# Four small moves in a four-layer kernel: merged load, shared clearing, bias in pieces, early table load

## The edit

The block of loads is gone: a `Start` object issues the same transfers in the first normalisation's block, with one semaphore for each quarter of x, and VectorE's moments and TensorE's transposes wait for what they need. VectorE clears the first half of `v` ahead of the moments; GpSimd clears the second half, then `mt`. The bias of the local attention is added tile by tile, in 16 instructions, from the event `top` of item 4 on. In the causal stage ScalarE runs one exponential of one column first, and makes the high part of chunk 1 after the raw copies of chunk 2.

```diff
-def load_stage(nc, M, args):
...
+class Start:
+    def __init__(self, nc, M, ctx, args):
+        self.nc, self.M, self.args = nc, M, args
+        self.x_in = [ctx.enter_context(nc.semaphore(f"ld_x_in{c}")) for c in range(NC)]
+        self.ident_in = ctx.enter_context(nc.semaphore("ld_ident_in"))
+    def load(self, sp):
...
+        for c in range(NC):
+            sp.dma_start(M.X[:, c * TPC:(c + 1) * TPC, :], x_v[:, c * TPC:(c + 1) * TPC, :]).then_inc(self.x_in[c], 16)
+        sp.dma_start(M.identF[:, :], args["identF"]).then_inc(self.ident_in, 16)
+        sp.dma_start(M.identH[:, :], args["identH"]).then_inc(self.ident_in, 16)
+        sp.dma_start(M.ln[:, :], args["ln"]).then_inc(self.ident_in, 16)
...
+def moments(nc, link, src, stats, t1, t2, mean, var, start=None):
     for t in range(NT):
+        if start and t % TPC == 0:
+            link.eng.wait_ge(start.x_in[t // TPC], 16)
         last = nc.vector.bn_stats(stats[:, t, :], src[:, t, :])
...
 def norm_stage(nc, M, name, src, dst, dstT, subtract_mean=True, weight=None, loads=(), loaded=None,
-               clear=()):
+               clear=(), wipe=(), start=None):
...
         def _(sp):
+            if start:
+                start.load(sp)
             for to, what in loads:
                 sp.dma_start(to, what).then_inc(loaded, 16)
...
         def _(dve):
+            link = Chain(dve, wiped)
+            for to, value in wipe:
+                link(nc.vector.memset(to, value))
             vector(dve)
...
         def _(pe):
+            if start:
+                pe.wait_ge(start.ident_in, 48)
...
-             clear=((mt[:, :, :, :, :], 0.0), (v[:, :, :, :], 0.0), (v[:, :, :, HD:HD + 1], 1.0)))
+             clear=((v[:, NLT // 2:, :, :], 0.0), (v[:, NLT // 2:, :, HD:HD + 1], 1.0), (mt[:, :, :, :, :], 0.0)),
+             wipe=((v[:, 0:NLT // 2, :, :], 0.0), (v[:, 0:NLT // 2, :, HD:HD + 1], 1.0)))
...
                 pool.wait_ge(w_in, 16 * len(loads))
-                nc.gpsimd.tensor_tensor(M.X[:, :, :], M.X[:, :, :], bo[:, :].unsqueeze(1).broadcast_to([P, NT, C]),
-                                        ALU.add).then_inc(biased, 1)
+                pool.wait_ge(read, AT["top", NG, 0] + 1)
+                for t in range(NT):
+                    last = nc.gpsimd.tensor_tensor(M.X[:, t, :], M.X[:, t, :], bo[:, :], ALU.add)
+                last.then_inc(biased, 1)
...
             def _(act):
+                act.wait_ge(w_in, 16 * len(loads))
+                nc.scalar.activation(o[:, 0, 0:1], sixteen[:, 0:1], ACT.Exp)
                 high_act(act, 0)
...
                         raw_act(act, c, m)
                         u = upto
-                high_act(act, 1)
+                        if c == 2 and m == 1:
+                            high_act(act, 1)
```

More of the change, by code:

```diff
@@ L51, in spread @@
     return ap.unsqueeze(2).broadcast_to([ap.shape[0], ap.shape[1], n])
-def load_stage(nc, M, args):
-    with ExitStack() as ctx:
-        loaded = ctx.enter_context(nc.semaphore("ld_loaded"))
-        block = ctx.enter_context(nc.Block())
-        x_v = args["x"].rearrange("o (t p) c -> p (o t) c", p=P)
[L61 to L71, removed]
+class Start:
[4 more added lines that the diff above has]
+    def load(self, sp):
+        M, args = self.M, self.args
+        x_v = args["x"].rearrange("o (t p) c -> p (o t) c", p=P)
+        for c in range(NC):
[4 more added lines that the diff above has]
+def moments(nc, link, src, stats, t1, t2, mean, var, start=None):
     for t in range(NT):
+        if start and t % TPC == 0:
+            link.eng.wait_ge(start.x_in[t // TPC], 16)
         last = nc.vector.bn_stats(stats[:, t, :], src[:, t, :])
@@ L84, in moments, with norm_rows @@
     return nc.vector.tensor_scalar(var[:, :], var[:, :], LN_EPS, None, ALU.add)
-def norm_rows(nc, M, ctx, name, src, dst, subtract_mean):
+def norm_rows(nc, M, ctx, name, src, dst, subtract_mean, start=None):
     def sb(n, shape, dt=F32):
@@ L101, in vector @@
         link = Chain(dve, step)
-        last = moments(nc, link, src, stats, t1, t2, mean, var)
+        last = moments(nc, link, src, stats, t1, t2, mean, var, start)
         if subtract_mean:
@@ L207, in norm_stage @@
 def norm_stage(nc, M, name, src, dst, dstT, subtract_mean=True, weight=None, loads=(), loaded=None,
-               clear=()):
+               clear=(), wipe=(), start=None):
     with ExitStack() as ctx:
-        vector, scalar, done = norm_rows(nc, M, ctx, name, src, dst, subtract_mean)
+        vector, scalar, done = norm_rows(nc, M, ctx, name, src, dst, subtract_mean, start)
+        wiped = ctx.enter_context(nc.semaphore(name + "wiped"))
         turned = ctx.enter_context(nc.semaphore(name + "turned"))
@@ L2152, in build @@
         M.ps = ctx.enter_context(nc.psum_tensor("ps", [P, 8, CH], F32))
-        load_stage(nc, M, args)
+        start = Start(nc, M, ctx, args)
         if stages >= 1:
-            local_attention(nc, M, args, partial(norm_stage, nc, M, "n0_", M.X, M.xn, M.xT))
+            local_attention(nc, M, args, partial(norm_stage, nc, M, "n0_", M.X, M.xn, M.xT, start=start))
         if stages >= 2:
```

## The computation

```python
x = x + local_attention(layernorm(x))     # 16 heads of 8, windows of 32 queries, 64 keys
x = x + fp4_ffn(layernorm(x))             # block-quantised gate/up/down, 352 hidden
x = x + cosine_attention(layernorm(x))    # 16 heads of 64, all 2048 keys
x = x + rmsnorm_block(layernorm(x))       # causal grouped-query attention (softmax over
                                          # earlier keys), then a mixture of 8 experts
```

## Where the time went without the edit

| what | value |
|---|---|
| time, median of 3 runs | 2123.95 us (2102.89 to 2129.25) |
| profiled execution: time, span | 2129.09 us, 2127.3 us |
| PE / PEld busy | 1882.9 us (89%) / 738.2 us (35%) |
| DVE busy | 1641.8 us (77%) |
| ACT busy | 1183.5 us (56%) |
| POOL busy | 348.8 us (16%) |
| mean granted TensorE clock | 0.894 of full speed |
| load of x, 4 transfers of 256 KB | 3.6 us from issue to landing (median) |

### Its profile

One profiled execution on the slowest core, in us unless ns is written; L12 is line 12 of the kernel. 1 busy time (PEld: TensorE's weight loads), 2 busy tenths in 40 slices (PEclk: granted clock), 3 DMA queues, 4 the chain that ended last, 5 costly groups with the idle time before them and its releaser, 6 DMA issues. The chain is left out here.

```text
span 2127.3 us, 34123 instructions
## 1 busy us (share of the span) xinstructions
PE 1882.9 (89%) x13234; PEld 738.2 (35%) x13234; DVE 1641.8 (77%) x2652; ACT 1183.5 (56%) x1617; POOL 348.8 (16%) x210
## 2 busy tenths in 40 slices
PE   5997455899999999999999999978999889996998
PEld 2564342333333333333333333223222222233665
DVE  6555976898888878888888888876787897884666
ACT  2322115776676767767667676544454676774322
POOL 3000002321323213232132321004100000000110
PEclk9776667999999999999999999987565797998999
DMA  1000001000000000000000000010000000000000
GB/s 53 2 2 12 0 1 41 1 1 1 1 1 1 1 1 1 1 1 1 1 1 1 1 1 1 1 49 20 1 1 1 1 2 1 1 2 3 16 23 28
DMA packets 11009, 14.80 MB, mean 7 GB/s; under 512 B 2016, under 2 KB 8928, under 8 KB 10336
## 3 DMA queue, kind: packets, MB, share of 16 engines
q1 hardware_dynamic: 10848, 12.61, 1.9%
HBM read 11.56 MB, written 1.05 MB: 6 GB/s over the span
## 5 line engine op out<-in xcount | busy, mean ns | idle before, releaser
L1242 DVE TENSOR_TENSOR ca_acc<-ca_acc,ca_prob 128x1024 f32<-128x1024 f32 x480 | 651.4, 1357 | 84.5 <-ACT ca_prob L1195 54.7
L1195 ACT ACTIVATE ca_prob<-ps,ca_shift 128x1024 f32<-128x1024 f32 x512 | 542.0, 1110 | 152.1 <-PE ps L1136 152.1
L1146 PE MATMUL ps<-ca_prob,ca_v 128*64 128x512 f32 x2048 | 496.3, 605 | 0.0
L1779 ACT ACTIVATE gq_prob<-ps 128x1024 f32<-128x1024 f32 (+3 forms) x320 | 272.6, 896 | 161.0 <-PE ps L1750 87.4
L1128 PE MATMUL ps<-ca_qhh,ca_kT 128*128 128x512 f16 x1024 | 270.7, 383 | 20.4 <-ACT ca_prob L1195 15.2
L1683 DVE TENSOR_REDUCE gq_part<-ps 128x1 f32<-128x512 f32 x384 | 241.5, 684 | 54.5 <-PE ps L1628 52.5
L1628 PE MATMUL ps<-gq_k,gq_qall 32*128 32x512 f16 (+3 forms) x640 | 205.0, 421 | 31.8 <-DVE gq_part L1683 21.1
L1146 PEld LDWEIGHTS ps<-ca_prob,ca_v 128*64 128x64 f32 x2048 | 124.5, 136 | 256.5 <-issue 255.5
L1082 POOL TENSOR_TENSOR ca_rnorm<-ca_norm,ca_minus_half 128x16 f32<-128x16 f32 x32 | 115.2, 3600 | 536.0 <-DVE ca_norm L1054 536.0
L1770 PE MATMUL ps<-gq_prob,gq_v 128*32 128x512 f32 (+3 forms) x1280 | 190.6, 675 | 0.4 <-ACT gq_o L1785 0.4
L1136 PE MATMUL ps<-ca_qlo,ca_kT 64*128 64x512 f16 x1024 | 156.4, 384 | 0.0
(11 more groups left out here) (273 smaller groups left out, 2375.6 us busy)
## 6 DMA issues: line engine op xcount, KB each, us to landing
ex_wgu<-in_mx_wgu SPq DMA_DIRECT2D x8, 256.0 KB, 2.6
ca_w<-in_ca_w SPq DMA_DIRECT2D x1, 1536.0 KB, 5.9
la_masks<-in_la_masks SPq DMA_DIRECT2D x1, 1040.0 KB, 5.0
x<-in_x SPq DMA_DIRECT2D x4, 256.0 KB, 3.6
gq_cos<-in_gq_cos SPq DMA_DIRECT2D x1, 1024.0 KB, 6.2
gq_sin<-in_gq_sin SPq DMA_DIRECT2D x1, 1024.0 KB, 7.1
ex_wd<-in_mx_wd SPq DMA_DIRECT2D x8, 128.0 KB, 2.7
out<-x SPq DMA_DIRECT2D x4, 256.0 KB, 2.4
```

The source lines that it names most:

```text
L1146: last = nc.tensor.matmul(psO[c % 2][j * DH:(j + 1) * DH, :], v[n % 2][:, kt, j * DH:(j + 1) * DH], prob[:, G % HELD, j, :], start=(kt == ...
L1195: nc.scalar.activation(prob[:, G % HELD, :, :], psS[G % 2], ACT.Exp, bias=shift[:, 0:1], scale=1.0 / (K_UP * Q_UP)).then_inc(probs, 1)
L1242: nc.vector.tensor_tensor(a, a, prob[:, G % HELD, :, :], ALU.add).then_inc(added, 1)
L1779: nc.scalar.activation(prob[:, S % HELD, :, a:CH], psS[S % 2][:, :, a:CH], ACT.Exp, scale=SC).then_inc(probs, 1)
```

## On the chip

Change in run time: -1.0%.

The changed kernel took 2101.67 us (median of 4 runs, 2095.47 to 2104.79) against 2125.55 us for the kernel before beside it (4 runs): ratio 0.9897, 95% interval 0.9857 to 0.9937. In ten later runs it took 2105.85 us against 2122.9 us (24 runs of before on the same chip): 0.992, interval 0.9883 to 0.9957. Runs over 1.5% above the fastest of their kernel, all at a mean granted clock of 0.890 or less, are left out of these and all later medians, counts and comparisons: four of the kernel before, and of the experiments six of the ten runs with the early table load alone and one with the early high part alone.

The account below looks back on a forecast made before the run. The prediction took the kernel as bound by TensorE and VectorE, with the change acting at two serial places: 2124 - 7 (start) - 2 (causal stage) = 2115 us, 2098 to 2129 in 8 of 10 cases; within 2%: 0.95.

Parts of the forecast that it names:

- Sum, 9 us: Whole kernel: 7 us won at the start and 2 in the causal stage, from 2124 to 2115 us.
- Start, 7 us: Load, moments, scaling, transposes: halved clearing ends VectorE's hold, about 8 us, or 3 if the clearings take turns; 7 taken.
- the 1.3 in the sum: At the start: VectorE's moments run to about 9.5 us instead of 10.8, beside 6.9 us from the hold.
- whether the two clearings hold each other: At the start: if VectorE's and GpSimd's clearings take turns, about 5 us more, and 3 us of gain stay.
- Bias, 0: Local attention's bias on GpSimd: off the path before and after, pieces done well ahead of the first need; 0 us.
- Causal stage, 2 us: GpSimd's 7.51 us wait for chunk 1's high part should go; the 1.28 us table load was partly covered; 2 us.
- the clock was set as unchanged in the sum: Whole kernel: 2124 - 7 - 2 = 2115 us holds no term for a changed TensorE clock.
- the way to a slower kernel: Causal stage's start: clock 0.60 instead of 0.76 costs 12 us; with lesser gains and bias costing VectorE 4.5, about 2137 us.

## Review

### Why the prediction was right in its sum and short of the measured gain

The kernel gained 23.9 us (ratio 0.9897, interval 0.9857 to 0.9937) where 9 were forecast; its 2101.67 us lie inside the forecast range of 2098 to 2129, near its lower end. The gain has two causes. The local attention begins 7.2 us earlier, because VectorE's hold of 7.06 us behind GpSimd's clearing is gone; at equal clock (runs of the same mean granted TensorE clock set side by side) this is worth 8 to 10 us, and it is the part that was forecast. The rest, some 15 us in the first four runs and 7 in ten later ones, is a higher mean granted clock: 0.904 to 0.909 in the first four runs, while the kernel before had a median of 0.897 to 0.898 on three chips. The runs tie it to one move: with ScalarE's high part of chunk 1 early, 41 of 52 runs had a clock of 0.904 or more, without it 19 of 104. With both causal moves undone the changed kernel took 2116.6 us against 2105.9, 10.7 more, and at equal clock nothing; with the table load alone undone it took 2105.9.

- **Sum, 9 us: right at equal clock, in part by terms that cancel.** Ten runs of the changed kernel lie 8.9 ± 1.4 us below the kernel before on the same chip, at equal clock. But the start gave somewhat more than its 7 us, and the causal stage none of its 2.
- **Start, 7 us: right, on the low side.** VectorE's hold of 7.06 us fell to 0.17, 6.9 of it as forecast. The moments began 0.45 us earlier instead of the 1.3 in the sum, since VectorE's clearing began only at 1.98 us; the local attention began 7.24 us earlier. The forecast left open whether the two clearings hold each other: they ran side by side. In whole runs at equal clock the merged load and the shared clearing alone won 8.0 ± 1.4 us, and the changed kernel with the causal moves undone 9.8 ± 1.4; their plain medians won only 2.8 and 6.3, at a clock 0.003 lower. With the start delayed again by 8.8 us the changed kernel was level with the kernel before at equal clock (+0.5 ± 1.5).
- **Bias, 0: right.** Alone it was worth +0.5 ± 1.4 us at equal clock (its plain median was 6.7 us longer, at a clock 0.004 lower). Its pieces take 6.64 us on GpSimd instead of 4.52.
- **Causal stage, 2 us: seen in the trace, not in whole runs.** The forecast took TensorE's wait of 1.63 us for GpSimd off the path. It is gone, but about half of it came back: two small VectorE instructions were held beside GpSimd's rotation, and TensorE waited 1.23 us behind them instead of 0.46. The third tile of shifted queries comes 2.0 us earlier after the stage's start. In whole runs at equal clock the two moves alone won nothing (+2.3 ± 1.5 us); their worth is the clock. The table load, moved away from the first exponential, gave nothing: undone alone, the kernel stayed at 2105.9 us.
- **The step that failed: the clock was set as unchanged in the sum,** and entered only as the way to a slower kernel (the denser start of the causal stage drawing 0.60, 12 us lost). Such shifts of some 10 us are real, but here the sign was the other one. The changed kernel had a mean clock 0.005 higher than the kernel before on the same chip (means 0.9043 and 0.8989), worth about 7 us at the measured 1.34 us per 0.001: 8.9 + 7.2 = 16 of the 17 us between those medians. The first four runs, at 0.904 to 0.909, were better still, and their 23.9 us hold some luck.
- **What stays open** is how the earlier high part raises the clock. It changes only the order of one ScalarE instruction in the causal stage, and no other reordering at that place was run. That TensorE's shorter wait keeps the clock up was argued and not shown, and the traces speak against it in that form: with the early high part the clock fell to 0.50 about 30 us into the stage as well. Where it differs is pointed to by the traces and not proved: the sixth row maximum of the causal stage came 149.8 to 150.4 us after its start in six executions with the early high part, and after 149.9 to 162.9 us in five without. The 10 us that the two first profiles differ in the local attention are not the change's: the same instructions from the same start took 161.6 us there in one execution and 181.6 in another.

The Trainium skill's page "TensorE: Matmul & The Clock Gate", section "Part 1: The HAM clock gate", says that the window in which TensorE's activity is watched runs freely and is not reset when a kernel starts, so that one kernel has a different number of slow matmuls at its start from run to run. The trace has such a difference between runs of the same instructions, by the 161.6 and 181.6 us above, but in the middle of a kernel; no run here shows that the window is its cause. The page puts the penalty of that ramp at the start under 1% of a typical kernel's span. The effect here is another and larger one: the granted clock falls and rises all through the kernel, and the unchanged kernel ran from 2102.7 to 2131.6 us with it on one chip, 1.4%.

### What to carry to other kernels

Where TensorE is busy but its granted clock moves between half and full, compare times at equal clock before a gain or loss of under 2% is put down to an edit; one profiled execution of each kernel will show stages that differ by chance. Small instructions that take microseconds on VectorE beside a long GpSimd instruction are a hold, and cutting the GpSimd work out of that moment gave the whole hold back here; but look where the GpSimd work goes, since it can hold the next small instructions there. A reordering can be worth more through the clock than the wait that it takes away, and only many runs show it.

### What the runs showed of the hardware

- A VectorE instruction on 16 columns was held for 7.06 us until GpSimd's clearing had ended, while the moments just before it, and later a clearing on VectorE itself (4.75 us beside GpSimd's 5.25), were not held. The hold is thus a matter of the instruction, and not of any work at the same time. With the chunk's high part early, GpSimd's rotation came to stand beside two such small instructions: they took 0.53 and 0.67 us instead of 0.20 and 0.23. The Trainium skill's page "SBUF — State Buffer", section "SBUF: two separate sides", says that VectorE and GpSimd share one pair of ports as an exclusive lock, held for a whole instruction, which only some kinds of VectorE instruction need; the trace agrees, by the 7.06 and the 0.17 us.
- The mean granted clock of one program, in a kernel that keeps TensorE 89% busy, ran from 0.892 to 0.912 on one chip (2131.6 to 2102.7 us) and from 0.884 to 0.908 on another (2142.8 to 2111.7 us).
- Not every stage took part in it: the cosine attention, at 0.98 of the clock, took 1107.19 to 1107.67 us in eleven executions, while the local attention, at 0.75 to 0.87, took 161.6 to 181.6 and the causal stage, at 0.79 to 0.83, 497.4 to 514.2. TensorE's busy share does not tell them apart: in the kernel before it was 94% in the cosine attention and 93% in the local attention.
